# Attention and mixture of experts: the first image's projection, normalisation and f16 parts moved across the boundary between the two blocks

### What does this kernel compute?

```python
x = x + _L0_conv_ref(_gn(x), ...)             # 16 images of 32 channels, 56 x 56
t = _to_tokens(x)                             # (16, 3136, 32)

# attention of each image, 3136 queries by 3136 keys, one head of 32
q, k, v = (einsum('bsd,de->bse', _ln_t(t), W) + b for W, b in ((Wq, bq), (Wk, bk), (Wv, bv)))
t = t + softmax(q @ k.T / sqrt(32)) @ v + _ln_t(t)

# the best 2 of 8 experts for each token, their weights a softmax over the two
y = _ln_t(t)
p = softmax(y @ router_w + router_b)
top_p, top_i = top_k(p, 2); top_p /= top_p.sum(-1)
expert_out = einsum('bnd,edc->bnec', y, expert_w) + expert_b
t = t + sum over the two of top_p * expert_out[top_i]
x = _from_tokens(t, x)
```

### Which lines change?

Image 0's work up to its f16 parts is moved from `finish` into the last steps of the last image's attention. TensorE projects five chunks of 128 tokens ahead of the scores of each of the steps 28 to 32 of 42, into two of the three banks that the maxima used. VectorE runs the division, the means, the variances, the scaling and the low parts after its last maximum. GpSimd adds the residual. ScalarE squares after the exponentials of step 38, takes the square root after the last exponential and before its last copy of the sums, and then copies the high parts. The sync engine no longer waits for the last stores at the end of `attend`; in `finish` the sync engine, ScalarE, GpSimd and VectorE wait for them first, and TensorE does not. Step 0 of `finish` on TensorE is turning image 0's parts, its router, its first two expert products, and then the whole projection of image 1, which stood at the head of that step before. The division of image 1 moves from step 0 to step 1. The tensors and semaphores concerned are now allocated ahead of both stages; these lines are left out here.

```diff
@@ -995,8 +1021,12 @@
-        o_out = [sem(f"o_out{b}") for b in range(B)]
+        chain = sem("chain")
+        o_out = fin.o_out
...
+        FIRST_O = STEPS - 14
+        PER_STEP = 5
+        psO = psX[:, 0:2]
@@ -1134,8 +1164,6 @@
             store(N - 1)
-            for b in range(B):
-                sp.wait_ge(o_out[b], 16 * len(range(b, N, B)))
 
@@ -1209,12 +1237,27 @@
 
+            def project_first(chunks):
+                if chunks[0] == 0:
+                    pe.wait_ge(x_done, turn_place(N - 1, PARTS - 1) + 1)
+                    pe.wait_ge(fin.w_ready, 1)
+                    pe.wait_ge(fin.sums_in[0], 16)
+                for k in chunks:
+                    h, q = (0, k) if k < NP else (1, k - NP)
+                    last = nc.tensor.matmul(psO[:, h, q * (C + 1):(q + 1) * (C + 1)], fin.SUMS[:, 0, k * P:(k + 1) * P],
+                                            fin.wv[:], start=True, stop=True)
+                    if k in (NP - 1, NC - 1):
+                        last.then_inc(fin.o_full, 1)
+
             pe.wait_ge(c_in, 16)
...
                     pairs = pairs_of(n, s)
+                    if n == N - 1 and FIRST_O <= s and (s - FIRST_O) * PER_STEP < NC:
+                        a = (s - FIRST_O) * PER_STEP
+                        project_first(range(a, min(a + PER_STEP, NC)))
                     scores(n, s, 0)
@@ -1263,7 +1306,15 @@
                     exponentials(n, s, 1)
+                    if n == N - 1 and s == STEPS - 4:
+                        act.wait_ge(fin.t1_cen, 1)
+                        nc.scalar.activation(fin.SQ[:], fin.XH[:], ACT.Square).then_inc(fin.t1_sq, 1)
+            act.wait_ge(fin.t1_var, 1)
+            nc.scalar.activation(fin.lrs[:], fin.lvar[:], ACT.Sqrt).then_inc(fin.t1_std, 1)
             keep(N - 1, NT - 1)
+            act.wait_ge(fin.xh_ready, 1)
+            for s in (0, 2):
+                nc.scalar.activation(fin.Z16[:, :, s, :], fin.XH[:], ACT.Copy).then_inc(fin.z_high, 1)
 
@@ -1316,6 +1367,9 @@
                     finish_weights()
+            pool.wait_ge(fin.o_done, 2)
+            pool.wait_ge(fin.res_in[0], 16)
+            nc.gpsimd.tensor_tensor(fin.T1[:, 0], fin.T1[:, 0], fin.RES[:, 0], ALU.add).then_inc(fin.t1_ready, 1)
 
@@ -1353,6 +1407,41 @@
 
+            done = [0]
+
+            def link(ins):
+                done[0] += 1
+                ins.then_inc(chain, 1)
+                dve.wait_ge(chain, done[0])
+
+            def per_token(a):
+                return a.unsqueeze(2).broadcast_to([P, a.shape[1], C])
+
+            def first_tokens():
+                for h in range(2):
+                    q = NP + h
+                    o, r = psO[:, h, 0:q * (C + 1)].rearrange("p (k c) -> p k c", c=C + 1), fin.rl[:, h, 0:q]
+                    dve.wait_ge(fin.o_full, h + 1)
+                    link(nc.vector.reciprocal(r, o[:, :, C]))
+                    nc.vector.tensor_tensor(fin.T1[:, 0, h * NP:h * NP + q, :], o[:, :, 0:C], per_token(r),
+                                            ALU.mult).then_inc(fin.o_done, 1)
+                dve.wait_ge(fin.t1_ready, 1)
+                link(nc.vector.tensor_reduce(fin.lsum[:], fin.T1[:, 0], AX.X, ALU.add))
+                nc.vector.scalar_tensor_tensor(out=fin.XH[:], in0=per_token(fin.lsum[:]), scalar=-1.0 / C, in1=fin.T1[:, 0],
+                                               op0=ALU.mult, op1=ALU.add).then_inc(fin.t1_cen, 1)
+                dve.wait_ge(fin.t1_sq, 1)
+                link(nc.vector.tensor_reduce(fin.lvar[:], fin.SQ[:], AX.X, ALU.add))
+                nc.vector.tensor_scalar(fin.lvar[:], fin.lvar[:], 1.0 / C, LN_EPS, ALU.mult, ALU.add).then_inc(fin.t1_var, 1)
+                dve.wait_ge(fin.t1_std, 1)
+                link(nc.vector.reciprocal(fin.lrs[:], fin.lrs[:]))
+                newton_rsqrt(link, nc.vector, fin.lrs[:], fin.lvar[:], fin.ltmp[:])
+                link(nc.vector.tensor_tensor(fin.XH[:], fin.XH[:], per_token(fin.lrs[:]), ALU.mult))
+                nc.vector.memset(fin.XH[:, :, 0:1], 1.0).then_inc(fin.xh_ready, 1)
+                dve.wait_ge(fin.xh_ready, 1)
+                dve.wait_ge(fin.z_high, 1)
+                link(nc.vector.tensor_tensor(fin.Z16[:, :, 1, :], fin.XH[:], fin.Z16[:, :, 0, :], ALU.subtract))
+                nc.vector.tensor_copy(fin.Z16[:, :, 3, :], fin.Z16[:, :, 1, :]).then_inc(fin.z16_ready, 1)
+
             nc.vector.memset(V[HALF:P, :, NF], 0.0)
@@ -1363,6 +1452,7 @@
                         maxima(m, i)
+            first_tokens()
 
...
@@ -1418,6 +1506,10 @@
                 step(n, n % TURN, n // 2)
+
+        def sums_stored(eng):
+            for b in range(AT_B):
+                eng.wait_ge(fin.o_out[b], 16 * len(range(b, N, AT_B)))
 
@@ -1448,6 +1540,7 @@
 
+            sums_stored(sp)
             steps(step)
@@ -1526,6 +1619,15 @@
 
+                if n == 0:
+                    pe.wait_ge(z16_ready, 1)
+                    pe.wait_ge(z_high, 2)
+                    turn_tokens(0, range(NC))
+                    for k in range(KSETS):
+                        router(0, 0, k)
+                    experts(0, 0, (0, 1))
+                    ahead(range(NC))
+                    return
                 weighed((2, 3))
@@ -1554,8 +1656,6 @@
 
-            pe.wait_ge(fin.w_ready, 1)
-            project(0, 0, 0, range(NC))
             steps(step)
@@ -1570,7 +1670,7 @@
                 b = c % 2
-                if n < N:
+                if 0 < n < N:
                     act.wait_ge(t1_cen, n + 1)
@@ -1578,11 +1678,11 @@
                 if n < N:
-                    act.wait_ge(xh_ready, n + 1)
                     if n > 0:
+                        act.wait_ge(xh_ready, n + 1)
                         act.wait_ge(k_full, n * KSETS)
-                    for s in (0, 2):
-                        nc.scalar.activation(Z16[:, :, s, :], XH[:], ACT.Copy).then_inc(z_high, 1)
+                        for s in (0, 2):
+                            nc.scalar.activation(Z16[:, :, s, :], XH[:], ACT.Copy).then_inc(z_high, 1)
                     for s in range(KSETS):
@@ -1592,6 +1692,7 @@
                     nc.scalar.activation(g2[:], gap[:], ACT.Exp).then_inc(gap_exp, 1)
+            sums_stored(act)
             steps(step)
@@ -1622,7 +1723,7 @@
 
-            residual(0, 0, 0)
+            sums_stored(pool)
             steps(step)
@@ -1671,6 +1772,13 @@
 
+            def tokens(n, c):
+                invert(n, 0)
+                invert(n, 1)
+                settled()
+                for h in range(2):
+                    divide(n, c, h)
+
             def step(n, c, r):
@@ -1679,34 +1787,33 @@
                 nxt = n + 1 < N
-                weigh(m, mb, (0, 1, 2))
-                dve.wait_ge(t1_ready, n + 1)
...
+                if n > 0:
+                    weigh(m, mb, (0, 1, 2))
+                    if n == 1:
+                        tokens(1, 1)
+                    dve.wait_ge(t1_ready, n + 1)
...
                 weigh(m, mb, (7, 8))
-                if nxt:
-                    invert(n + 1, 0)
-                    invert(n + 1, 1)
-                    settled()
-                    for h in range(2):
-                        divide(n + 1, (c + 1) % TURN, h)
+                if nxt and n > 0:
+                    tokens(n + 1, (c + 1) % TURN)
@@ -1738,12 +1845,10 @@
 
+            sums_stored(dve)
             for b, t in enumerate((top1, top2)):
                 nc.vector.memset(t[:], 0.0).then_inc(out_done[b], FREE_OUT)
-            for h in range(2):
-                invert(0, h)
-                settled()
-                divide(0, 0, h)
+                dve.wait_ge(out_done[b], FREE_OUT)
             steps(step)
```

More of the change, by code:

```diff
@@ L64 @@
     res_in: object
+    T1: object
+    XH: object
+    SQ: object
+    Z16: object
+    rl: object
+    lsum: object
+    lvar: object
+    lrs: object
+    ltmp: object
+    o_full: object
+    o_done: object
+    t1_ready: object
+    t1_cen: object
+    t1_sq: object
+    t1_var: object
+    t1_std: object
+    xh_ready: object
+    z_high: object
+    z16_ready: object
+    o_out: object
 class Places(NamedTuple):
@@ L107 @@
 FI_LOADS = 3 + 6 * G
+AT_B = 3
 def finish_tensors(nc, ctx):
@@ L119, in finish_tensors @@
                  sb("SUMS", [P, 2, NC * P]), sb("RES", [P, 2, NC, C]), sem("w_in"), sem("w_zero"), sem("w_step"),
-                 sem("w_ready"), [sem(f"sums_in{b}") for b in range(2)], [sem(f"res_in{b}") for b in range(2)])
+                 sem("w_ready"), [sem(f"sums_in{b}") for b in range(2)], [sem(f"res_in{b}") for b in range(2)],
+                 sb("T1", [P, 4, NC, C]), sb("XH", [P, NC, C]), sb("SQ", [P, NC, C]), sb("Z16", [P, NC, G, C], F16),
+                 sb("rl", [P, 2, NP + 1]), sb("lsum", [P, NC]), sb("lvar", [P, NC]), sb("lrs", [P, NC]),
+                 sb("ltmp", [P, NC]), sem("o_full"), sem("o_done"), sem("t1_ready"), sem("t1_cen"), sem("t1_sq"),
```

(43 more changed lines are left out.)

### What does the profiler show before the change?

How to read it: one execution, slowest core, us unless ns; L and a number is a source line. 1 busy time by engine, 2 the same in 40 slices (tenths; PEclk the granted TensorE clock), 3 DMA queues, 4 the chain that set the end, 5 groups by cost and what they waited for, 6 DMA issues and landing times. The chain is left out here.

```text
span 2702.3 us, 46968 instructions
## 1 busy us (share of the span) xinstructions
PE 2410.5 (89%) x18454; PEld 973.5 (36%) x18454; DVE 2324.5 (86%) x4150; ACT 1593.5 (59%) x2090; POOL 408.6 (15%) x456
## 2 busy tenths in 40 slices
PE   3878888369999999999999999999999998898886
PEld 1343333112222222222222222222222224787875
DVE  4577776689999999999999999999999992889997
ACT  1243343427777777777777777777777775343333
POOL 0021111300000000100000000000000000466666
PEclk9989899659999999999999999999999998667777
DMA  7696684320202222012022022021020001132231
GB/s 171 162 250 202 198 253 139 142 78 1 61 1 61 53 75 61 27 35 61 1 61 60 1 61 61 1 60 40 22 61 4 22 25 54 67 108 86 95 108 24
DMA packets 68110, 206.29 MB, mean 76 GB/s; under 512 B 20630, under 2 KB 33554, under 8 KB 61234
## 3 DMA queue, kind: packets, MB, share of 16 engines
q1 hardware_dynamic: 64034, 185.27, 24.7%
q0 software_dynamic: 3040, 15.57, 1.5%
q10 hardware_dynamic: 816, 2.46, 0.3%
HBM read 80.14 MB, written 61.31 MB: 52 GB/s over the span
## 5 line engine op out<-in xcount | busy, mean ns | idle before, releaser
L1331 DVE TENSOR_REDUCE at_XM<-at_psX 128x1 f32<-128x448 f32 x2688 | 1546.1, 620 | 92.0 <-PE at_psX L1182 71.2
L1248 ACT ACTIVATE at_PR<-at_psS 128x896 f32<-128x896 f32 x1344 | 1163.1, 915 | 454.4 <-PE at_psS L1158 452.4
L1200 PE MATMUL at_psV<-at_PR,at_V 128*32 128x448 f32 x5376 | 645.2, 552 | 0.1
L1158 PE MATMUL at_psS<-at_US,at_KS 128*128 128x448 f16 x2688 | 637.0, 357 | 0.7 <-ACT at_PR L1248 0.2
L1182 PE MATMUL at_psX<-at_KS,at_US 64*128 64x448 f16 x1344 | 490.5, 365 | 65.0 <-DVE at_XM L1331 42.7
L1182 PE MATMUL at_psX<-at_KS,at_UH 64*128 64x448 f16 x1344 | 490.5, 365 | 0.0
L1182 PEld LDWEIGHTS at_psX<-at_KS,at_US 64*128 64x128 f16 x1344 | 124.6, 93 | 721.5 <-DVE at_XM L1331 662.0
L1158 PEld LDWEIGHTS at_psS<-at_US,at_KS 128*128 128x128 f16 x2688 | 200.9, 98 | 273.8 <-ACT at_PR L1248 117.1
L1297 POOL CAST at_mrow<-at_mt 7x128 f16<-7x128 f32 x64 | 18.0, 281 | 1612.9 <-DVE at_mt L1350 1260.1
L1602 POOL TENSOR_TENSOR fi_WE<-fi_WE 128x256 f32<-128x256 f32 (+1 forms) x224 | 214.8, 984 | 101.5 <-DVE fi_WE L1656 101.1
L1465 PE MATMUL fi_psO<-fi_wv,fi_SUMS 128*128 128x33 f32 x800 | 153.0, 364 | 6.4 <-PEq L951 6.4
(11 more groups left out here) (199 smaller groups left out, 2010.0 us busy)
## 6 DMA issues: line engine op xcount, KB each, us to landing
sums<-at_O SPq DMA_DIRECT2D x16, 1568.0 KB, 6.3
fi_SUMS<-sums SPq DMA_DIRECT2D x16, 1568.0 KB, 6.8
sb_stacks<-sb_T SPq DMA_DIRECT2D x64, 270.5 KB, 7.3
sb_stacks<-sb_Xp SPq DMA_DIRECT2D x64, 248.8 KB, 10.2
sb_stacks<-sb_Xp SPq DMA_DIRECT2D x64, 248.0 KB, 5.9
sb_stacks<-sb_T SPq DMA_DIRECT2D x64, 172.5 KB, 11.4
at_KS<-key_stacks SPq DMA_DIRECT2D x32, 208.0 KB, 6.8
fi_RES<-residual SPq DMA_DIRECT2D x16, 400.0 KB, 7.2
```

The source lines that it names most:

```text
L1158: last = nc.tensor.matmul(psS[:, at % 2, k, 0:TILE], KS[:, b, (2 * c + k) * P:(2 * c + k + 1) * P], US[:, b, t * TILE:(t + 1) * TILE], sta ...
L1200: last = nc.tensor.matmul(psV[C * q:C * q + C, 0:TILE], V[:, b, G * k + q, :], PR[:, (n * 2 * STEPS + 2 * q4 + q // 2) % PRS, q % 2, :], s ...
L1248: nc.scalar.activation(PR[:, f % PRS], psS[:, at % 2, :, 0:TILE], ACT.Exp).then_inc(p_ready, 1)
L1331: nc.vector.tensor_reduce(o, psX[:, (at + j) % 3, 0:TILE], AX.X, ALU.max).then_inc(x_done, 1)
```

### How fast was the old version?

| | |
|---|---|
| median of 3 runs (lowest, highest) | 2697.78 us (2696.98, 2702.96) |
| the profiled execution's own time | 2704.11 us |
| its span | 2702.3 us |
| TensorE busy (share of the span) | 2410.5 us (89%) |
| VectorE busy | 2324.5 us (86%) |
| ScalarE busy | 1593.5 us (59%) |
| GpSimd busy | 408.6 us (15%) |
| mean granted TensorE clock | 0.925 |

### What was expected?

The prediction saw a serial chain at the seam, with VectorE and GpSimd empty and ScalarE and TensorE nearly full in attention's last stretch. Terms -24 +4 +1 +5 +3 = -11 us gave 2686.8 us, range 2680.0 to 2692.0.

### What happened to the run time?

Run time stayed within half a per cent, down by 0.44%.

| | before | changed |
|---|---|---|
| median of 8 runs (lowest, highest) | 2701.43 us (2694.81, 2706.0) | 2688.39 us (2682.45, 2695.5) |
| ratio, 95% interval | | 0.9956 [0.9941, 0.9972] |
| span of the profiled execution | 2702.3 us | 2686.5 us |

The kernel became faster by 0.44%, 11.9 us of 2701.4, with an interval from 7.6 to 15.9 us; this goes by the ratio, the two medians lie 13.0 us apart. The two profiled spans differ by 15.8 us, but 3.4 of these lie ahead of the place of the change: the last thing that VectorE does for attention, the minimum in line 1353 of the kernel before (1407 of the changed one), starts at 2240.33 and at 2236.91.

The account below looks back on a forecast made before the run.

Parts of the forecast that it names:

- The chain: Seam between attention and finish: most of image 0's serial chain moves into attention, copies of turned parts start 24 us earlier.
- TensorE's passes and ScalarE's squares within attention: Attention's last stretch: 50 passes, about 5.4 us at full clock, partly in gaps, cost 4 us; squares delay ScalarE, 1 us.
- The second image's projection: Finish, between first and next expert products: 10.8 us at half clock, some 6 covered by choice of experts, costing 5 us.
- Division and residual of image 1: Finish, before image 1's mean: division and GpSimd residual (1.87 us) now stand alone instead of under other work, costing 3 us.
- TensorE at full clock across the boundary: Seam: if TensorE kept full clock, the second image's projection would be covered, time about 2682 us; no separate chance given.
- The two engines locking each other for 15 us: Loaded attention steps: ScalarE and TensorE lock, losing 15 us rather than 5; second image costs full 10.8 and more; near 2700 us.

### Why was the prediction right?

The prediction was 2686.8 us, 11 us less than before, in a range of 2680 to 2692. Measured were 2688.4 us against 2701.4, and by the ratio 11.9 us less. The forecast was counted from 2697.8 us, the median of three runs; eight runs gave 2701.4, so the gain is the fairer comparison. The main cause of the gain is that a serial chain of 24 us at the start of the finish (projection, division, residual, normalisation and f16 parts of image 0), in which mostly one engine worked at a time, now runs beside attention's last steps, with VectorE and GpSimd otherwise empty there. From the last copy of attention's sums to the first copy of image 0's turned parts it took 29.7 us before (2273.06 to 2302.76) and takes 5.8 us now (2274.90 to 2280.68): 23.9 us. With this move alone, and the old wait for the last store at the end of attention kept, that distance was 6.9 us and the kernel 0.36% faster than before (ratio 0.9964, interval 0.9951 to 0.9978). Of the 11.8 us by which the full change brings forward image 1's weights of the experts, the move alone kept 10.6. These and the leads below are counted from the last instruction that VectorE does for attention, which the change leaves alone.

- **The chain, said to be worth 24 us.** It was 23.9. The step given for where it ends was not quite right: the copies of the turned parts were said to start when the store lands. They started half a microsecond after it, for the chain ran on behind the last exponential: root, scaling, high and low parts to 2279.08, then the meeting of the engines, then eight chunks turned. With the sync engine's wait put back the turning began only 1.1 us later. So chain and store end almost together, which is why the number was right. The prediction had the last parts fall under the store's landing without adding them up, and left out the meeting and the turning; that these came to half a microsecond over it and not more was luck.
- **TensorE's passes and ScalarE's squares within attention, said to cost 4 and 1 us.** The last exponential came 5.1 us later, as summed. How the 5.1 us divide is less sure. With 42 of the 50 passes left out the last exponential came 2.9 us earlier, but that execution lost 1.1 to 1.4 us ahead of them to a stretch at half clock, which the changed kernel did not have. With this set aside, all 50 cost some 4.8 to 5.1 us, an estimate by proportion. They took 6.0 us of TensorE, five groups of 1.20 us, and not the 5.4 of the prediction, and the gaps (TensorE 16.51 and ScalarE 15.20 us busy of 17 before) took up only a part. No run left out the squares, 0.86 us.
- **The second image's projection, said to stand open for 5 us of its 10.8.** It was 4.3: the lead over the kernel before shrank from 18.6 us at the first weighing of expert products to 14.3 at the second pair of them. With 21 of its 25 chunks left out those products came 4.3 us earlier. Before, this projection ran under the chain that the change moved away; what it had been hidden under was gone.
- **Division and residual of image 1, said to cost 3 us.** The lead shrank by another 3.6 us, to 10.7, at the mean of image 1. Then 1.1 came back up to that image's weights. In that stretch VectorE had waited 2.2 us for TensorE's expert products before, and waited 0.7 us now; that this is the reason was not tested.
- **TensorE at full clock across the boundary, the other case at 2682 us.** It did not happen. The projection of image 1 took 10.71 us in the changed kernel at a granted clock of 0.50, 1.2 GHz. The Trainium skill, in "TensorE: Matmul & The Clock Gate", section "Part 1: The HAM clock gate (the 'warmup' mystery)", says that "the default state is throttled, and activity releases the throttle". The trace agrees in part: the clock was 1.00 through attention's last steps and 0.50 after TensorE had idled 5.42 us at the boundary, but the projection, 10.70 us busy of 10.70, did not release it, and there the measurement decides.
- **The two engines locking each other for 15 us, the way to the slower side.** It did not happen either: 5.1 us.

The two parts of the change do not add up. The store's wait removed alone gave 7.3 us by time (ratio 0.9973, interval 0.9962 to 0.9984), as TensorE's projection then started 4.8 us sooner after the last exponential and its first passes ran at full clock, which saved 1.8 us more. At image 1's weights that was 4.7 us, and 6.1 counted from the last exponential, as this execution too lost 1.4 us to a stretch at half clock in attention. On top of the move the same removal gave about 1 us.

What stays open: whether the 14 image steps behind carry any of the differences. They are the same instructions in all kernels and took 342.4 to 346.6 us. The longest of these steps, 25.8 us, ran at a mean granted clock of 0.67, and the shortest, 24.2 us, at 0.79; both kinds stood in the kernel before. What makes the clock differ between them isn't shown, and one profile each can't tell more.

### What carries over to other kernels?

Where two stages meet at a boundary of all engines, follow the chain from the last work of the one to the first full load of the other, and move what needs only early data into the engines that the first stage leaves empty. Then look for what that chain used to hide: here a projection of 10.7 us stood open by 4.3, and a division with its residual by 3.6, together a third of the 24 us won. And a wait is priced by what else ends at the same time: 4.8 us when the work behind it began with the wait, 1.1 us when the work itself ended there. Last, before two traces are compared, look at the granted clock near the place from which is counted: a stretch at half clock shifted the last exponential by 1.4 us with no edit to cause it.

### What did the runs show of the hardware?

TensorE's clock fell to half also while TensorE worked without a break. With the wait alone removed it idled 1.56 us after attention and then ran f32 passes of 33 columns one behind the other; the mean granted clock was 0.93 from 2270 to 2273 and 0.50 from 2273 on. Within attention of the changed kernel, with the same passes between those of 448 columns, it stayed at 1.00. So saving most of the idle time at the boundary kept the clock up for only about 2 us of the passes.

The clock can also differ between executions of the same instructions. In the 2 us ahead of VectorE's last minimum of attention TensorE was busy for 0.6 us in all six profiled kernels, which are alike up to there and just behind it. In two of them (with the wait alone changed, and with 42 passes of image 0 left out) the clock then stood at 0.50 for some 3 us, in the other four at 1.00; eight matmuls of 448 columns took 1.72 us there instead of 0.96. What decides between the two isn't shown.

The load of ScalarE's table for the root took 1.28 us and began 0.02 us after the last exponential (2272.93 to 2272.95). The Trainium skill, "ScalarE: Activation LUTs", section "What ACT_TABLE_LOAD costs", gives about 1283 ns for the load, which the trace bears out, and about 1380 ns of drain beside it, which this trace doesn't show on either side of the load: the root started at 2274.24, right at its end. Here the measurement decides.
